# A selective-scan layer with a feed-forward layer: the read-out y by matmuls of four tokens, and a rebuilt head

## The edit

- y: one matmul takes four neighbouring tokens (4 x 128 = 512 moving columns) in place of one. Its weights are 32 columns of a wider `c_cols`, in which token m of the four fills its own pair of columns, so that the products of unlike tokens land beside the wanted ones. The sums fill 512 columns of `y_ps`; ScalarE copies all of them (before: VectorE, 128 columns), and four matmuls with constant 0/1 matrices (`turn_y_by`) pick and turn them, in place of one transpose.
- The head: the copy of A gets buffers of its own (`a_parts`, `a_exp`), its split moves from step -3 to step -2; the `tensor_scalar` operations that make x_ln and x_hat become `scalar_tensor_tensor` and `tensor_tensor` with a broadcast operand; xn_t is made ahead of xd_t; SyncE's queue has an order of its own until step -1; the zeroing of `c_cols` moves from step -2 to -1; the first input units are placed by ScalarE (even) and VectorE (odd), with signals of their own; the first tile's dt is summed two slots earlier.

```diff
     W = TC + 1
+    QUAD = 4
+    QUADS = TC // (G * QUAD)
+    C_STEP = 32 + 2 * QUAD
     UNITS = 8
...
         dx_rows = sb("dx_rows", [P, 2, G, QT, P], BF16)
-        c_cols = sb("c_cols", [P, 2, TC, 32])
+        c_cols = sb("c_cols", [P, 2, G, QUADS * C_STEP])
+        turn_y_by = sb("turn_y_by", [P, QUAD, H2, TC // QUAD])
...
+        def dt_slot(st, slot):
+            return PROJECT_DT_B + 1 if st.r == -LEAD else slot
         def dx_slot(st):
...
                 r = st.r
-                first = r == -1
                 load_delta(st, 1, 0)
-                if first:
-                    sp.wait_ge(rows_zeroed.handle, 1)
-                else:
-                    load_b(st, 0)
+                load_b(st, 0)
                 load_dx(st, 0)
-                if first:
-                    sp.wait_ge(*st.of(delta_written, 1))
-                    for half in range(2):
-                        load_delta(Step(0), 0, half)
                 load_delta(st, 1, 1)
                 if is_tile(r + LEAD + 1):
-                    sp.wait_ge(*st.of(normed, LEAD, 1))
-                    load_x(r + LEAD + 1)
-                if r == -LEAD:
-                    load_a()
-                    write_b(Step(-2))
+                    next_x(st)
                 if is_tile(r - 1):
...
                     sp.dma_start(out[(r - 2) * P:(r - 1) * P, :], y_out[:, :]).then_inc(out_stored.handle, 16)
-                if not first:
-                    sp.wait_ge(*st.of(delta_written, 1))
-                    load_delta(Step(r + 1), 0, 0)
-                if r == -2:
-                    load_b(Step(-1), 0)
+                sp.wait_ge(*st.of(delta_written, 1))
+                load_delta(Step(r + 1), 0, 0)
+                if is_tile(r + 2):
                     write_dx(st)
                     write_delta(st)
-                elif is_tile(r + 2):
-                    write_dx(st)
-                    write_delta(st)
-                if r > -LEAD and is_tile(r + LEAD):
+                if is_tile(r + LEAD):
                     write_b(Step(r + 1))
-                if not first:
-                    load_delta(Step(r + 1), 0, 1)
-            run_steps(step)
+                load_delta(Step(r + 1), 0, 1)
+            def next_x(st):
+                sp.wait_ge(*st.of(normed, LEAD, 1))
+                load_x(st.r + LEAD + 1)
+            def first_steps():
+                next_x(Step(-3))
+                write_b(Step(-2))
+                load_b(Step(-1), 0)
+                next_x(Step(-2))
+                write_dx(Step(-2))
+                sp.wait_ge(rows_zeroed.handle, 1)
+                load_dx(Step(-1), 0)
+                write_delta(Step(-2))
+                load_a()
+                sp.wait_ge(*Step(-1).of(delta_written, 1))
+                for half in range(2):
+                    load_delta(Step(0), 0, half)
+                load_b(Step(-1), 1)
+                load_dx(Step(-1), 1)
+                write_b(Step(-1))
+                next_x(Step(-1))
+                write_dx(Step(-1))
+                write_delta(Step(-1))
+                write_b(Step(0))
+            first_steps()
+            for i in range(TILES + LAG):
+                step(Step(i))
...
                 if last_chunk(st, k) and s == 1:
-                    pe.wait_ge(*st.of(input_placed, 0))
+                    pe.wait_ge(*st.of(input_placed, 0, UNITS))
                 if st.r == 0 and k == 0 and s == 0:
-                    pe.wait_ge(*st.of(input_placed, 0, 8))
+                    pe.wait_ge(first_placed[0].handle, UNITS // 2)
                 if s % 4 == 0:
...
                 filled = first_input_ps(s) if first_chunk(st, k) else input_ps
-                pe.wait_ge(*st.of(input_placed, 0, 8 * (k + 1) + s - (1 if first_chunk(st, k) else 0)))
+                if first_chunk(st, k):
+                    if s >= 2:
+                        pe.wait_ge(first_placed[s % 2].handle, s // 2)
+                else:
+                    if 2 * st.r + k == 0 and s == 0:
+                        pe.wait_ge(first_placed[1].handle, UNITS // 2)
+                    pe.wait_ge(*st.of(input_placed, 0, 8 * k + s))
                 if s == 0:
...
+            def quad_of(k, q, g):
+                first = 1 + QUAD * (G * q + g)
+                return state[:, k, :, first:first + QUAD].rearrange("p d m -> p m d")
             def last_y_sum(st, part):
...
                 pe.wait_ge(*st.of(scanned, 0, UNITS + (part + 1) * units))
-                for q in range(QT):
+                for q in range(QUADS):
                     for g in range(G):
-                        t = QT * g + q
-                        last = mm(input_ps[32 * g:32 * g + 32, ch], c_cols[:, 1, t, :], state[:, 1, ch, 1 + G * q + g],
-                                  start=(q == 0), stop=(q == QT - 1))
+                        sums = input_ps[32 * g:32 * g + 32, 0:QUAD * P].rearrange("p (m d) -> p m d", m=QUAD)
+                        last = mm(sums[:, :, ch], c_cols[:, 1, g, 32 * q:32 * (q + 1)], quad_of(1, q, g)[:, :, ch],
+                                  start=(q == 0), stop=(q == QUADS - 1))
                 if part == LAST_Y_PARTS - 1:
...
                     pe.wait_ge(*st.of(xn_made, LEAD))
-                pe.transpose(tr_ps[:, 0:P], y_tok[:, :], ident[:, :]).then_inc(y_turned.handle, 1)
+                pe.wait_ge(*st.of(z_made, 0, k - 2))
+                for m in range(QUAD):
+                    turned = tr_ps[:, 0:P].rearrange("p (h q m) -> p m h q", h=H2, m=QUAD)
+                    last = mm(turned[:, m, :, :], y_tok[:, m * P:(m + 1) * P], turn_y_by[:, m, :, :],
+                              start=True, stop=True)
+                last.then_inc(y_turned.handle, 1)
...
                 kp = (k + 1) % 2
+                if s % 2:
+                    return
                 if s == 0:
...
                     pe.wait_ge(*st.of(scanned, 0, 8 * k))
-                for n in range(2):
-                    for g in range(G):
-                        t = QT * g + 2 * s + n
-                        last = mm(y_ps[32 * g:32 * g + 32, 0:P], c_cols[:, kp, t, :], state[:, kp, :, 1 + G * (2 * s + n) + g],
-                                  start=(s == 0 and n == 0), stop=(s == UNITS - 1 and n == 1))
-                if s == UNITS - 1:
+                q = s // 2
+                for g in range(G):
+                    last = mm(y_ps[32 * g:32 * g + 32, :], c_cols[:, kp, g, 32 * q:32 * (q + 1)], quad_of(kp, q, g),
+                              start=(q == 0), stop=(q == QUADS - 1))
+                if q == QUADS - 1:
                     last.then_inc(y_summed.handle, 1)
...
                     pe.wait_ge(a_loaded.handle, 16 * G)
+                if r == LAG - 1:
+                    pe.wait_ge(y_turn_ready.handle, 1)
                 if r == LAG:
...
                     last.then_inc(projected.handle, 1)
-                if slot == SUM_DT and is_tile(r + LEAD):
+                if slot == dt_slot(st, SUM_DT) and is_tile(r + LEAD):
                     pe.wait_ge(*st.of(proj_copied, LEAD, 1))
...
             act.wait_ge(per_row_loaded.handle, 16)
-            act.activation(sp_e[:, :, 0:NS], A_log_sb, ACT.Exp).then_inc(setup_act.handle, 1)
+            act.activation(a_exp[:, :, :], A_log_sb, ACT.Exp).then_inc(setup_act.handle, 1)
             act.wait_ge(setup_done.handle, 1)
...
                 act.wait_ge(*st.of(input_filled, 0, 8 * (k + 1) + s + 1))
-                if s == UNITS - 1:
+                if s == UNITS - 1 and not first_chunk(st, k):
                     act.wait_ge(*st.of(carried, 0, 2 * k + 2))
...
                                filled[:, :].rearrange("p (t d) -> p d t", t=2 * G),
-                               ACT.Copy).then_inc(input_placed.handle, 1)
+                               ACT.Copy).then_inc(first_placed[0].handle if first_chunk(st, k) else input_placed.handle, 1)
...
                         for unit in first_units(st, slot):
-                            place_input(st, 1, unit, first_input_ps(unit))
-                        if slot == TAKE_T and is_tile(r + LEAD):
+                            if unit % 2 == 0:
+                                place_input(st, 1, unit, first_input_ps(unit))
+                        if slot == dt_slot(st, TAKE_T) and is_tile(r + LEAD):
...
                                .then_inc(r_made.handle, 1)
+                        for c in range(2):
+                            if slot == y_slot(st, c, 0) and is_chunk(2 * st.r + c - 2):
+                                copy_y(st, c)
                         split_parts(st, slot)
                         run_finish(feed_forward, st, slot)
+            def copy_y(st, k):
+                act.wait_ge(*st.of(y_summed, 0, k - 1))
+                act.wait_ge(*st.of(y_turned, 0, k - 2))
+                sums = y_ps if 2 * st.r + k - 2 < CHUNKS - 1 else input_ps
+                act.activation(y_tok[:, :].rearrange("p (m g q) -> p m g q", m=QUAD, g=G),
```

(79 more changed lines are left out.)

## The computation

```python
x = x + scan_layer(_layernorm(x))          # x: (32, 512, 256)
x = x + ffn(_layernorm(x))

def scan_layer(x):                          # DIM 256, N_STATE 64, DT_RANK 64
    xn = layernorm(x) * ln_w + ln_b
    proj = xn @ w_xproj                     # 256 -> 64 (dt) + 64 (B) + 64 (C)
    delta = softplus(dtr @ w_dt + b_dt)
    A = -exp(A_log)
    def step(h, (dt, bt, xt, ct)):          # over the 512 tokens of a sequence
        h = exp(dt[..., None] * A) * h + (dt * xt)[..., None] * bt[:, None, :]
        y = einsum('bdn,bn->bd', h, ct)
        return h, y
    return (y + x * Dp) @ w_out

def ffn(x):                                 # M 64, INNER 16
    s = x @ Win + bin_
    h = relu(s[..., None] * W1 + b1)
    g = einsum('btmh,mh->btm', h, W2) + b2
    return g @ Wout + bout
```

## The kernel as it stood

| what | before |
| --- | --- |
| time, median of 3 runs (lowest to highest) | 854.35 us (854.02 to 855.62) |
| the profiled execution: time; span of its slowest core (all cores) | 856.0 us; 853.9 us (844.5 to 853.9) |
| granted TensorE clock, mean of each core | 0.943 to 0.958 |
| busy, share of the span: VectorE, TensorE, ScalarE, GpSimd | 86%, 81%, 73%, 28% |
| VectorE: 256 scans of 16 channels x 65 | 594.8 us, 2345 ns each |
| VectorE: 32 copies of y | 8.2 us, 263 ns each |
| TensorE: 3968 records of the y matmuls | 281.0 us busy |
| ScalarE: one placing of 1024 columns | 1129 ns |
| chain of work that ended last, by engine | PE 40%, DVE 39%, issue 11%, ACT 6% |

### Its profile

The page is one execution under the profiler, slowest core; times in us unless marked ns, Lnnn a source line. Parts: engine busy times, 40 slices in busy tenths (PEclk is TensorE's granted clock), DMA queues, the critical chain, the costliest instruction groups (busy, mean ns, idle before and its releaser), DMA issues.

```text
span 853.9 us, 17088 instructions; the slowest of 8 cores (844.5 to 853.9 us)
## 1 busy us (share of the span) xinstructions
PE 695.7 (81%) x6720; PEld 367.6 (43%) x6720; DVE 735.1 (86%) x761; ACT 623.8 (73%) x898; POOL 240.1 (28%) x176
## 2 busy tenths in 40 slices
PE   0547696979889797979889797988979798999995
PEld 0313343535444453535444453544435353444463
DVE  8316999998999989898988989898998989999981
ACT  0337696878968687887968687896868788887923
POOL 6411514150421515141241414042141514111010
PEclk9999798999999899999989999998999999999996
DMA  2322222222121112222112222212121221211000
GB/s 65 79 58 59 67 48 70 43 82 48 57 59 48 64 44 76 48 69 53 49 61 49 66 48 77 53 58 60 41 69 44 72 49 62 54 54 45 22 15 12
DMA packets 72003, 46.88 MB, mean 55 GB/s; under 512 B 56042, under 2 KB 62380, under 8 KB 71852
## 3 DMA queue, kind: packets, MB, share of 16 engines
q1 hardware_dynamic: 71924, 45.80, 19.4%
HBM read 34.05 MB, written 11.73 MB: 54 GB/s over the span
## 4 chain that ended last, share of the span: by engine, by line
PE 40%; DVE 39%; issue 11%; ACT 6%; SPq 2%; DMA 1%; POOL 0%; DVEq 0%; POOLq 0%; ACTq 0%
DVE state L910 26%; PE y_ps L593 14%; PE input_ps L554 8%; PE exponent_ps L541 6%; ACT decay L754 2%; DVE x_ln L984 2%; ACT state L742 2%; PE post_ps L716 2%; PE post_ps L692 1%; ACT hidden L842 1%; PE proj_ps L645 1%; PE proj_ps L642 1%; PE post_ps L723 1%; DVE xn_t L997 1%; PE proj_ps L656 1%
## 5 line engine op out<-in xcount | busy, mean ns | idle before, releaser
L910 DVE TENSOR_TENSOR_SCAN state<-decay,state 128x1040 f32<-128x1040 f32 x256 | 594.8, 2345 | 40.3 <-ACT decay L754 36.8
L742 ACT ACTIVATE state<-input_ps 128x1024 f32<-128x1024 f32 x252 | 284.4, 1129 | 132.8 <-PE input_ps L554 131.3
L593 PE MATMUL y_ps<-state,c_cols 128*32 128x128 f32 x3968 | 281.0, 411 | 81.3 <-DVE y_tok L929 74.3
L754 ACT ACTIVATE decay<-exponent_ps 128x1024 f32<-128x1024 f32 x252 | 265.3, 1053 | 14.5 <-PE exponent_ps L541 13.4
L593 PEld LDWEIGHTS y_ps<-state,c_cols 128*32 128x32 f32 x3968 | 125.2, 120 | 166.7 <-issue 135.9
L541 PE MATMUL exponent_ps<-delta_rows,a_rows 128*128 128x256 bf16 x1008 | 157.2, 280 | 19.5 <-ACT decay L754 19.0
L554 PE MATMUL input_ps<-dx_rows,b_rows 128*128 128x512 bf16 x504 | 161.2, 403 | 2.3 <-ACT state L742 2.3
L1054 POOL COPY state<-state 128x64 f32<-128x64 f32 x56 | 47.0, 839 | 367.7 <-DVE state L910 367.7
L541 PEld LDWEIGHTS exponent_ps<-delta_rows,a_rows 128*128 128x128 bf16 x1008 | 88.8, 100 | 84.5 <-ACT decay L754 57.7
L554 PEld LDWEIGHTS input_ps<-dx_rows,b_rows 128*128 128x128 bf16 x504 | 29.6, 99 | 111.4 <-issue 85.1
L355 POOL CAST delta_parts_sb<-sp_t 128x256 bf16<-128x256 f32 x15 | 33.6, 2241 | 88.6 <-DVE sp_e L351 88.6
(11 more groups left out here) (124 smaller groups left out, 553.9 us busy)
## 6 DMA issues: line engine op xcount, KB each, us to landing
b_rows<-b_parts SPq DMA_DIRECT2D x128, 72.0 KB
dx_rows<-dx_parts SPq DMA_DIRECT2D x128, 72.0 KB
delta_rows<-delta_parts SPq DMA_DIRECT2D x256, 36.0 KB
b_parts<-b_parts_sb SPq DMA_DIRECT2D x64, 48.0 KB, 1.9
dx_parts<-dx_parts_sb SPq DMA_DIRECT2D x64, 48.0 KB, 2.0
delta_parts<-delta_parts_sb SPq DMA_DIRECT2D x32, 96.0 KB, 2.2
x_in<-in_x SPq DMA_DIRECT2D x16, 128.0 KB, 2.3
x_res<-in_x SPq DMA_DIRECT2D x16, 128.0 KB, 2.2
```

The costliest lines, as they stand in the source:

```text
L593: last = mm(y_ps[32 * g:32 * g + 32, 0:P], c_cols[:, kp, t, :], state[:, kp, :, 1 + G * (2 * s + n) + g], start=(s == 0 and n == 0), stop= ...
L742: act.activation(state[:, (k + 1) % 2, :, 1 + 2 * G * s:1 + 2 * G * (s + 1)], filled[:, :].rearrange("p (t d) -> p d t", t=2 * G), ACT.Cop ...
L754: act.activation(decay[:, s % 4, :, 1:W], exponent_of(st, k, s)[:, :].rearrange("p (d t) -> p d t", t=TC), ACT.Exp).then_inc(decay_made.ha ...
L910: dve.tensor_tensor_scan(stretch, decay[:, s % 4, :, :].rearrange("p d t -> p (d t)"), stretch, 0.0, ALU.mult, ALU.add).then_inc(scanned.h ...
```

## Forecast, written ahead of the run

The prediction took VectorE as the bound once TensorE leaves the loop, and summed 854 - 28 (idle time) - 8 (y copies) - 12 (head) = 806 us, range 790 to 832; faster 0.91, same 0.02, slower 0.07.

## Measured

The edit cost 3.1% of the run time.

The changed kernel takes 880.96 us (median of 4 runs, 880.78 to 882.87) where the kernel before takes 854.73 us: ratio 1.0311, 95% interval 1.0294 to 1.0329. It is slower by 26 us, although the head got shorter and there are a quarter as many y matmuls.

What follows compares the result with a forecast made beforehand.

Steps and rivals of the forecast that it cites:

- The price of y: y matmuls in the loop: 66 ns may be a record's starting cost; longer records save TensorE some 10 us per tile.
- The rival, strips that overlap only 1.6 times: y matmuls: TensorE gains nothing or loses up to 0.7 us per slot over 250 slots, about 950 us; slower 0.07.
- TensorE's order in the slots: Loop of scan, y matmuls, input matmuls, placing, next scan: TensorE, then behind, would leave it; no term for lost hiding.
- 8 us from the y copies leaving VectorE: y copies move from VectorE to ScalarE: 8 us gained, from 8.2 us on VectorE by the costliest groups.
- 28 us of VectorE's idle time regained by a faster TensorE: Scan loop, 80 to 800 us: of VectorE's 53 us idle, 28 us regained once TensorE leaves the loop.
- The head, 12 us: Before the first scans: x_ln free of GpSimd's memset, first input matmul's wait 10 us shorter, delta rows last; 12 us.

## Afterwards

### Why the prediction was wrong

The main cause: the change gathers the y matmuls of two slots in every second slot. Then two input fills follow each other on one PSUM buffer, and TensorE waits for ScalarE to empty it, 60.1 us in all where it was 2.3 us. Gathering alone, on the old one-token matmuls with everything else equal, took the kernel from 849.67 to 874.25 us, 24.6 us; the rest of the new y adds 6.7 us up to 880.96 us. With matmuls of two tokens, so that y stands in every slot again, this wait was 1.5 us and the time 849.15 us. The forecast of 806 us had two faults: the gain from longer matmuls, which was not there, and this wait, which was not in its sum.

- **The price of y: a y matmul may be bound by the start of a record, so fewer and longer ones save 10 us a tile: wrong, the step that failed first.** The prediction read 66 ns a record as that cost, and forecast 0.9 us for two slots of y. They take 1.97 us after and 2.10 us before; the old one-token matmuls, gathered in the same way, take 1.99 us, so the length of a matmul gains nothing. Records of one strip follow each other and the four strips run side by side: 16 records of 128 columns are four rounds of 0.26 us, 8 records of 512 columns two rounds of 1 us; both are 2 ns a column. In the state, neighbouring channels of a token lie 65 elements apart, before and after the change. With neighbouring elements of a constant tile as moving data the same 8 records took 1.00 us, near the forecast 0.9. The prediction had taken the time of a column, 112 ns for 128, from matmuls that read neighbouring elements.
- Two readings of the traces narrow the cause of the 2 ns to that read. After the last scan, with ScalarE idle, matmuls on the state still cost 1.9 ns a column. And the four-token matmuls of two slots took 2.03 us at a granted clock of 1.00 (2.4 GHz) and 2.04 us at 0.50 (1.2 GHz), where those on the constant tile took 1.06 and 1.93 us. A kernel in which only the step differs was not run.
- The Trainium skill, page "SBUF — State Buffer", section "Door 1: The DMA port swizzle", says that accesses within one 16-byte line run at full bandwidth and that each access to a new line pays. The halved speed at a step of 260 bytes agrees with it.
- **The rival, strips that overlap only 1.6 times (112/66 is 1.7): its forecast that TensorE gains nothing came true, its mechanism did not.** With two of the four strips in each slot, 4 records took 2.02 us, as long as 8 records on four strips, and the kernel 1002.5 us. So all four strips run at once, each at half speed. Its upper end does not follow from its own numbers: 0.7 us over 250 slots is 175 us, which would end above 1000 us and not at 950.
- **TensorE's order in the slots: not in the sum, and the step that made the kernel slower.** The sum counted what y costs and not what it hides. Before, y and exponents filled the 1.1 us in which ScalarE empties the input buffer. Even with y at 1.00 us for two slots, on the constant tile, the wait was 52.4 us and the time 836.58 us (one run), above the upper end of the forecast.
- **8 us from the y copies leaving VectorE: no sign of them.** With two tokens a matmul the copies are on ScalarE, y stands in every slot, and the time equals that of the kernel with the copies on VectorE (849.15 and 849.67 us); it also has two turning matmuls, and the copies were not moved alone. TensorE's wait of 74.3 us for VectorE's copy became one of 59.5 us for the last scan and 16.3 us for ScalarE's copy: the copy stood right behind the scan that y needs anyway.
- **28 us of VectorE's idle time regained by a faster TensorE: too much even with a fast y.** Between 440 and 800 us VectorE was busy 333.27 us before and 337.58 us with y at half its time; 22 of 27 us stayed idle. In that kernel y was still gathered; a fast y in every slot was not run, so how much of the 28 us it would regain is open.
- **The turning of y by four matmuls: left out of the sum.** Without three of them in each chunk the changed kernel took 871.83 us, 9.1 us less.
- **The head, 12 us: right in kind, too large.** The first norm took 0.48 us beside a memset in place of 10.43 us, as argued from a tensor_tensor that was not held up beside another GpSimd operation. The first input matmul came 15.2 us earlier, the first scan 8.2 us, and the head alone gave 5.0 us (849.67 us). Last came not the delta rows, as the prediction has it (their issues end at 47.21 us): SyncE's queue stands on the chain of the head until 55.27 us, and its last DMA, a write of B of 3.61 us, is what the preparation of the next tile waits for ahead of the first exponents.
- The Trainium skill, page "SBUF — State Buffer", section "SBUF: two separate sides", says that VectorE and GpSimd share one pair of ports as an exclusive lock, and that an operation with two SBUF inputs is held up only by a GpSimd operation that reads SBUF. The trace agrees for the memset, which reads nothing: the form with two tensor inputs was not held up by it. For a GpSimd operation that reads SBUF the trace shows little of a hold-up: before the change, such a form took 0.47 us beside one (at 28.93 us), and 0.42 us with GpSimd idle (at 30.35 us).

### What to carry to other kernels

Before fewer and longer matmuls are counted as a gain, compare them with matmuls of the same kind of moving operand: here matmuls on state elements 65 apart cost 2 ns a column with 128, 256 and 512 columns. Ask of each operation in an engine's order not only what it takes but what it hides: two fills of a single-buffered PSUM tile need other work between them, about as long as its emptying (here 1.1 us). When a forecast gain rests on one unit price, one run with another operand layout measures that price.

### What the runs showed of the hardware that was not expected

Four matmuls on four strips of 32 output partitions ran fully side by side: 8 records of 512 f32 columns in 1.97 us, and 4 records on two strips in the same 2.0 us. An f32 record with its 512 moving elements 65 apart took about 1 us, and 0.5 us with neighbours in another tile. With the step of 65 the 8 records took the same at either level of TensorE's clock, 2.03 us at a granted clock of 1.00 and 2.04 us at 0.50, while with neighbours they took 1.06 and 1.93 us.
